# Products for the row maxima on 64 rows each, an item's first scores beside the next item's differences

**Profile.** How to read it: one execution, slowest core, us unless ns; L and a number is a source line. 1 busy time by engine, 2 the same in 40 slices (tenths; PEclk the granted TensorE clock), 3 DMA queues, 4 the chain that set the end, 5 groups by cost and what they waited for, 6 DMA issues and landing times.

```text
span 1041.3 us, 18534 instructions
## 1 busy us (share of the span) xinstructions
PE 739.0 (71%) x6361; PEld 408.9 (39%) x6361; DVE 717.0 (69%) x2084; ACT 456.8 (44%) x940; POOL 330.6 (32%) x569
## 2 busy tenths in 40 slices
PE   5852895285288788788787887887887886544980
PEld 4742574142034343244343333343433434533760
DVE  3485211456888998998998889889988965681111
ACT  4310114555146566566565565564664664201120
POOL 3006002313434344444434444343443410032006
PEclk9955898587569999999999899898998998556995
DMA  9401202166600030030030210300300000002013
GB/s 269 152 1 39 68 20 74 29 207 168 138 1 1 2 66 2 2 65 2 18 49 2 49 18 2 65 2 2 66 2 1 2 2 1 1 23 76 20 28 81
DMA packets 43574, 47.18 MB, mean 45 GB/s; under 512 B 4525, under 2 KB 35093, under 8 KB 43350
## 3 DMA queue, kind: packets, MB, share of 16 engines
q1 hardware_dynamic: 41430, 41.75, 15.7%
q0 software_dynamic: 2048, 4.20, 1.3%
HBM read 25.78 MB, written 18.84 MB: 43 GB/s over the span
## 4 chain that ended last, share of the span: by engine, by line
DVE 41%; PE 24%; issue 10%; ACT 4%; POOL 2%; DMA 1%; SPq 1%; DVEq 0%; POOLq 0%; ACTq 0%; PEldq 0%
PE PS L932 22%; DVE top L1524 13%; DVE arena L1526 12%; DVE larger L1537 5%; DVE mh L1550 2%; POOL XN L596 1%; DVE arena L1382 1%; DVE arena L1384 1%; DVE mh L1553 1%; PE PS L963 1%; ACT arena L870 1%; DVE XN L1309 1%; ACT arena L820 1%; POOL XS L590 1%; DVE mx L1537 1%
## 5 line engine op out<-in xcount | busy, mean ns | idle before, releaser
L1524 DVE MAX8 top<-arena 128x8 f32<-128x1024 f32 (+7 forms) x256 | 194.2, 759 | 18.8 <-POOLq L635 9.1
L870 ACT ACTIVATE arena<-PS 128x512 f32<-128x512 f32 x288 | 169.2, 596 | 77.4 <-PE PS L932 76.0
L932 PE MATMUL PS<-arena 128*128 128x256 bf16 (+7 forms) x896 | 188.9, 291 | 1.9 <-DMA arena<-in_L_attn_a_W_k_dram 1.6
L1526 DVE MATCH_REPLACE8 arena<-top,arena 128x1024 f32<-128x1024 f32 (+7 forms) x256 | 189.8, 741 | 0.0
L878 ACT ACTIVATE GAIN<-PS 128x512 f32<-128x512 f32 (+4 forms) x176 | 91.4, 519 | 140.1 <-PE PS L932 136.7
L1537 DVE CUSTOM_DVE_ANT_0 larger<-PS,GAIN 128x512 bf16<-128x512 f32 (+7 forms) x256 | 109.3, 450 | 44.3 <-PE PS L932 39.3
L932 PE MATMUL PS<-arena,VA 128*9 128x128 f32 x2304 | 108.8, 275 | 15.0 <-ACT arena L870 9.0
L932 PE MATMUL PS<-ident_b,BIAS 128*128 128x512 bf16 x288 | 112.8, 392 | 2.3 <-ACT arena L870 2.3
L932 PEld LDWEIGHTS PS<-arena 128*128 128x128 bf16 (+1 forms) x896 | 87.3, 111 | 48.9 <-issue 8.4
L626 POOL TENSOR_SCALAR arena<-arena 128x1024 f32<-128x1024 f32 (+3 forms) x64 | 42.7, 668 | 180.7 <-ACT arena L861 175.4
L932 PE MATMUL PS<-BIASD,ident_b 128*128 128x512 bf16 (+7 forms) x256 | 72.0, 312 | 24.5 <-POOL BIASD L663 12.3
(11 more groups left out here) (163 smaller groups left out, 1249.1 us busy)
## 6 DMA issues: line engine op xcount, KB each, us to landing
arena<-stacks SPq DMA_DIRECT2D x32, 192.0 KB
big<-idx_by_pair SPq DMA_DIRECT2D x32, 128.0 KB, 2.8
stacks<-arena SPq DMA_DIRECT2D x8, 384.0 KB, 2.9
XS<-arena SPq DMA_DIRECT2D x1, 2112.0 KB, 18.7
W1s<-in_L_ffn_W_dram SPq DMA_DIRECT2D x1, 2048.0 KB, 9.6
idx_by_pair<-big SPq DMA_DIRECT2D x4, 512.0 KB, 3.1
stacks<-arena SPq DMA_DIRECT2D x8, 256.0 KB, 3.2
arena<-XS SPq DMA_DIRECT2D x14, 128.0 KB, 2.3
```

Of the source, the lines that this page charges most:

```text
L870: act.activation(PROB[n % 4], PS[:, 4 + n % 2, :], ACT.Exp, scale=HD ** -0.5).then_inc(prob_ready, 1)
L932: return pe.matmul(out_, lhsT, rhs, start=start, stop=stop, skip_group_check=True)
L1524: dve.max(top8[:, :], kv).then_inc(top_step, 1)
L1526: dve.match_replace(kv, top8[:, :], kv, TAKEN).then_inc(top_step, 1)
```

**Timings so far.**

- time, median of 3 runs: 1043.04 us (1036.42 to 1044.06)
- the profiled execution: its time, its span: 1043.51 us, 1041.3 us
- PE busy (TensorE matmuls): 739.0 us, 71%
- DVE busy (VectorE): 717.0 us, 69%
- ACT busy (ScalarE): 456.8 us, 44%
- POOL busy (GpSimd): 330.6 us, 32%
- mean granted TensorE clock: 0.853

**Task.**

```python
def _gsa_forward(x, W_Iq, W_Ik, W_Iw, gate_bias, head_importance_bias, W_q, W_k, W_v, W_gv, W_go, W_o):
    ...
    q_I = (x @ W_Iq.T).reshape(B, T, HI, D_IDX)
    k_I = (x @ W_Ik.T).reshape(B, T, HI, D_IDX)
    ...
    match_logits = jnp.einsum('bqhd,bkhd->bhqk', q_I, k_I)
    match_logits = match_logits + gate_bias[None, :, None, None]
    match_gate = jax.nn.sigmoid(match_logits)
    ...
    k_t = jnp.clip(jnp.floor(K_BASE * var_t / 1.0), K_MIN, K_MAX).astype(jnp.int32)
    ...
    _, top_idx = jax.lax.top_k(imp_sel, k_limit)
    ...
    bias = jnp.where(sel, jnp.array(0.0, q.dtype), min_val)
    scores = jnp.einsum('bhqd,bhkd->bhqk', q, k) / jnp.sqrt(jnp.array(hd, q.dtype)) + bias
    attn = jax.nn.softmax(scores, axis=-1)
    o = jnp.einsum('bhqk,bhkd->bhqd', attn, v)
    o = jnp.transpose(o, (0, 2, 1, 3)).reshape(B, T, C)
    g_o = jax.nn.sigmoid(x @ W_go.T)
    return o * g_o @ W_o.T
...
x = L0_attn_a_x
x = x + _L0_attn_a_ref(_layernorm(x, axis=-1), ...)
x = x + _L0_ffn_ref(_layernorm(x, axis=-1), ...)
x = x + _L0_attn_b_ref(_layernorm(x, axis=-1), ...)
x = x + _L0_ffn_ref(_layernorm(x, axis=-1), ...)
return x
```

**Change tried.** The heads of a two-head item now have the same parity: (0, 2) and (1, 3) in place of (0, 1) and (2, 3). In units of more than one item the products of queries and keys use only the 64 rows of their head; masks still use all 128. The order on TensorE changes too: the masks of item i, then the masks of the differences of item i + 1, then in turn a product of item i and a product of the differences of item i + 1, which has the other half of the rows and the other bank. Before, the differences of item i + 1 came after the scores of the slot. Units with one item of four heads keep 128 rows.

```diff
--- before.py
+++ after.py
@@ -72,7 +72,7 @@
     half = P * (qt + 1) // 2
     n = min(512 // half, HPI)
     n = n if n != 3 else 2
-    return [(h, n, half) for h in range(0, HPI, n)]
+    return [(tuple(range(h, HPI, HPI // n)), half) for h in range(HPI // n)]
 
 
 MX_BASE = [0]
@@ -869,13 +869,13 @@
                     act.wait_ge(pv_step, HPI * (n - 3))
                 act.activation(PROB[n % 4], PS[:, 4 + n % 2, :], ACT.Exp, scale=HD ** -0.5).then_inc(prob_ready, 1)
 
-            def gain(j, i, h0, nh, half):
+            def gain(j, i, heads, half):
 
                 n = MX_BASE[j] + i
                 act.wait_ge(step_ready, n + 1)
                 if n >= 2:
                     act.wait_ge(mx_read, n - 1)
-                act.activation(GAIN[n % 2][:, 0:nh * half], PS[:, 3, 0:nh * half], ACT.Relu).then_inc(gain_ready, 1)
+                act.activation(GAIN[n % 2][:, 0:len(heads) * half], PS[:, 3, 0:len(heads) * half], ACT.Relu).then_inc(gain_ready, 1)
 
             def take_output(j):
                 act.wait_ge(pv_step, HPI * KB_BASE[j + 1])
@@ -1153,37 +1153,51 @@
                     ins = mm(PS[:, half, 0:n], IQ[s][rows, qt * P:(qt + 1) * P], IK[s][rows, n * half:n * (half + 1)])
                 ins.then_inc(ld_ready, 1)
 
-            def step_up(j, i, h0, nh, half):
-
-                pair, qt = UNITS[j]
-                s, q0, nb = pair % 2, qt * P, qt + 1
-                n = MX_BASE[j] + i
+            def stacked_rows(heads, h):
+
+                return slice(64 * (h % 2), 64 * (h % 2) + 64) if len(heads) < HPI else slice(0, P)
+
+            def evens(v):
+                return v.rearrange("p (b h t) -> p b h t", h=2, t=64)[:, :, 0, :]
+
+            def step_masks(j, i, heads, half):
+
                 if i == 0:
                     pe.wait_ge(biasd_ready, j + 1)
                     if j % QT == 0:
-                        pe.wait_ge(staged_qkv[s], 16 * QKV_DMAS * loads(pair))
-                if n >= 1:
-                    pe.wait_ge(gain_ready, n)
-                for h in range(h0, h0 + nh):
-                    o_ = PS[:, 3, (h - h0) * half:(h - h0 + 1) * half]
-                    mm(o_, ident_b[:, :], BIASD[j % 2][:, 0:half], True, False)
-                    ins = mm(o_, QS[s][:, h // 2, h % 2, q0:q0 + P], KD[s][:, h // 2, 0:half], False, True)
-                ins.then_inc(step_ready, 1)
-
-            def first(j, i, h0, nh, half):
+                        pe.wait_ge(staged_qkv[UNITS[j][0] % 2], 16 * QKV_DMAS * loads(UNITS[j][0]))
+                if MX_BASE[j] + i >= 1:
+                    pe.wait_ge(gain_ready, MX_BASE[j] + i)
+                for k in range(len(heads)):
+                    mm(PS[:, 3, k * half:(k + 1) * half], ident_b[:, :], BIASD[j % 2][:, 0:half], True, False)
+
+            def step_product(j, i, heads, half, k):
 
                 pair, qt = UNITS[j]
-                s, q0, nb = pair % 2, qt * P, qt + 1
-                n = MX_BASE[j] + i
-                if n >= 1:
-                    pe.wait_ge(mx_read, n)
-                even = BIAS[j % BIASES][:, 0:2 * half].rearrange("p (b h t) -> p b h t", h=2, t=64)[:, :, 0, :]
-                for h in range(h0, h0 + nh):
-                    keys = KS[s][:, h // 2, 0:2 * half].rearrange("p (b h t) -> p b h t", h=2, t=64)[:, :, 0, :]
-                    o_ = PS[:, 2, (h - h0) * half:(h - h0 + 1) * half].rearrange("p (b t) -> p b t", t=64)
-                    mm(o_, ident_b[:, :], even, True, False)
-                    ins = mm(o_, QS[s][:, h // 2, h % 2, q0:q0 + P], keys, False, True)
-                ins.then_inc(first_ready, 1)
+                s, h = pair % 2, heads[k]
+                r = stacked_rows(heads, h)
+                ins = mm(PS[:, 3, k * half:(k + 1) * half], QS[s][r, h // 2, h % 2, qt * P:qt * P + P],
+                         KD[s][r, h // 2, 0:half], False, True)
+                if k == len(heads) - 1:
+                    ins.then_inc(step_ready, 1)
+
+            def first_masks(j, i, heads, half):
+
+                if MX_BASE[j] + i >= 1:
+                    pe.wait_ge(mx_read, MX_BASE[j] + i)
+                for k in range(len(heads)):
+                    mm(PS[:, 2, k * half:(k + 1) * half].rearrange("p (b t) -> p b t", t=64), ident_b[:, :],
+                       evens(BIAS[j % BIASES][:, 0:2 * half]), True, False)
+
+            def first_product(j, i, heads, half, k):
+
+                pair, qt = UNITS[j]
+                s, h = pair % 2, heads[k]
+                r = stacked_rows(heads, h)
+                ins = mm(PS[:, 2, k * half:(k + 1) * half].rearrange("p (b t) -> p b t", t=64),
+                         QS[s][r, h // 2, h % 2, qt * P:qt * P + P], evens(KS[s][r, h // 2, 0:2 * half]), False, True)
+                if k == len(heads) - 1:
+                    ins.then_inc(first_ready, 1)
 
             def max_rows(j):
 
@@ -1241,16 +1255,22 @@
                 for r in range(SLOTS8):
                     due = share(items, 6, r)
                     if due and due[0][0] == 0:
-                        step_up(m, 0, *items[0][1])
+                        step_masks(m, 0, *items[0][1])
+                        for k in range(len(items[0][1][0])):
+                            step_product(m, 0, *items[0][1], k)
                     for i, item in due:
-                        first(m, i, *item)
+                        ahead = i + 1 < len(items)
+                        first_masks(m, i, *item)
+                        if ahead:
+                            step_masks(m, i + 1, *items[i + 1][1])
+                        for k in range(len(item[0])):
+                            first_product(m, i, *item, k)
+                            if ahead:
+                                step_product(m, i + 1, *items[i + 1][1], k)
                     for kb in share(blocks, SLOTS8, r):
                         scores(u, kb)
                         if kb >= 2:
                             values(u, kb - 2)
-                    for i, item in due:
-                        if i + 1 < len(items):
-                            step_up(m, i + 1, *items[i + 1][1])
                     if r == 0 and 0 <= j - LAG_ROWS < NU:
                         max_rows(j - LAG_ROWS)
                     if r == 4 and 0 <= j - LAG_OUT:
@@ -1525,15 +1545,15 @@
                 else:
                     dve.match_replace(kv, top8[:, :], kv, TAKEN).then_inc(top_step, 1)
 
-            def row_max(j, i, h0, nh, half):
+            def row_max(j, i, heads, half):
 
                 n = MX_BASE[j] + i
                 dve.wait_ge(first_ready, n + 1)
                 dve.wait_ge(gain_ready, n + 1)
                 if i == 0 and j >= 1:
                     dve.wait_ge(mx_step, 2 * j)
-                for h in range(h0, h0 + nh):
-                    cols = slice((h - h0) * half, (h - h0 + 1) * half)
+                for k, h in enumerate(heads):
+                    cols = slice(k * half, (k + 1) * half)
                     ins = dve.tensor_tensor_reduce(larger[:, cols], PS[:, 2, cols], GAIN[n % 2][:, cols], 1.0, FUTURE,
                                                    ALU.add, ALU.max, mx[:, h:h + 1])
                 ins.then_inc(mx_read, 1)
```

**Forecast.** It took VectorE as busiest in the sparse attention (91.7 of 100 us, TensorE 81.8), with two-item units bound by its searches. Terms: 1043 + 8 + 6 - 10 = 1047 us, 8 times in 10 between 1031 and 1062 us.

**After the run.**

| | before | after |
|---|---|---|
| time, median | 1043.55 us (1036.42 to 1047.98) | 1108.78 us (1104.16 to 1114.66) |
| span of the profiled execution | 1041.3 us | 1104.0 us |
| PE busy | 739.0 us | 783.0 us |
| DVE busy | 717.0 us | 726.1 us |
| mean granted TensorE clock | 0.853 | 0.817 |

The account below looks back on a forecast made before the run.

Parts of the forecast that it names:

- The delay at the second item: Second item of the 32 four-item units: one more mask matmul before its product, 0.17 to 0.21 us each, 6 us added.
- The delay at the first item: First item of the 32 four-item units: next item's masks wait for the gain before the product, 0.25 us each, 8 us added.
- two-item units were said not to move: Units with two items: bound by VectorE's long searches, so their time should not change.
- The 21 us that pairing was to save on TensorE: Item products and next step products run at once on two row halves: 2.6 us per pair, 21 us over 8 pairs.
- The 10 us expected back from VectorE's waits: Before the row maxima, mostly at the third item: perhaps a third of VectorE's 33.5 us wait comes back, 10 us.

**Why the prediction was wrong.**

It said 1047 us, 1031 to 1062; 1108.78 us was measured. The main cause is that the change makes TensorE late where VectorE waits for it: over the span VectorE's idle time ahead of the row maxima grew from 44.3 to 92.3 us, 48 of the 65 us that were lost. TensorE is late by the new order and by the switches between 128 and 64 rows, and it then also spends more of its time at the lower granted clock. A smaller part, some 7 us, is that VectorE's copies of the maxima and the subtractions behind them now more often stand behind an instruction of GpSimd.

Taken apart in the sequence order, rows, clock, the loss splits so. The order costs 25.7 us, measured with the clock held up (from 1033.7 to 1059.4 us, both with matmuls that feed nothing ahead of tile 7). The row switches add 4 to 8 us at the full clock, worked out from units at that clock. The rest, some 32 to 35 us, is more time at 1.2 GHz; 12.7 us of it went when such matmuls were put ahead of tile 7 in both kernels (the distance fell from 65.2 to 52.5 us). About half of the loss is thus the clock. Some 12 us of this come with the order alone (it cost 37.8 us without those matmuls and 25.7 with them), the rest with the 64 rows. The causes do not simply add: 64 rows in the old order took 1103.6 us, 60 us more than before, of which 0.6 us in each unit of tile 6 and 0.8 us in each of tile 4 at the full clock. Taken first, the switches would get a larger share.

**The delay at the second item was sized at 0.17 to 0.21 us; in tile 6 it was 0.96 us.** This is the step that failed in the order. The prediction counted one more mask matmul ahead of the item's product, and in tiles 7, 5 and 4 that is what came (0.22, 0.17 and 0.14 us, with all 128 rows and the clock held up). But that mask waits for the gain of the same item, and the prediction took this gain to be long ready, as in the trace before. In tile 6 the change itself made it late: TensorE now stops for the first item's gain before it forms that item's scores, so the attention scores of the slot start 1.9 to 2.0 us after the transposes instead of 0.88 us, ScalarE takes their exponential first, in its fixed order, and the second gain only then. With the new order and full rows, in a unit of tile 6 the mask of the item stood at 564.00, the next at 564.97, VectorE started at 565.55; before the change mask and start were 0.59 us apart, now 1.55 us. Taking the gain ahead of the exponential brought 0.74 us of tile 6 back, though the kernel's time did not fall (1115.35 us), as the clock fell further.

**The delay at the first item, 0.15 to 0.5 us, did not show with the order alone.** There, with the clock held up, VectorE's wait before the first row maximum is at most 0.1 us longer than before in any of the four tiles: the search beside it covers the delay. With 64 rows as well it is 0.29 us in tile 5, 0.05 in tile 6 and 0.18 more than before in tile 4, at the full clock. The sum added 14 us for the two items, and with the order alone VectorE's waits grew by 12 us at the full clock. That these are close is luck: the 8 us of the first item did not come, and tile 6 alone made up for them.

**There was no term for VectorE and GpSimd getting in each other's way, and two-item units were said not to move.** Tile 2 went from 10.03 to 10.59 us (10.78 with the order alone), tile 3 from 10.17 to 9.86 us at the full clock. At the full clock VectorE never waits for TensorE there. With the order alone its copy of the maxima (128x4) began just behind an instruction of GpSimd instead of just ahead of it in tiles 4 and 2, and took 0.95 and 0.73 us instead of 0.18 us; in tile 3 it took 0.42 instead of 0.57 us. Over all tiles this made 12 of the 25.7 us of the order. In the changed kernel the copies took 0.69 us in tile 4 and 0.53 us in tile 2.

**There was no term for the change between 128 and 64 rows.** The masks still use all rows and the products half, so every product or pair of products is entered and left by a switch. For 448 columns, matmuls follow each other after 0.19 us before the change and after 0.28 to 0.29 us across a switch; for 512 columns at 1.2 GHz after 0.40 to 0.43 us and 0.53 to 0.57 us. The 21 us that pairing was to save on TensorE were sized without this: a pair of 448 columns saves 0.19 us and its two switches take 0.20 us. A unit of four items pairs three times, saving 0.57 us, and switches ten times, costing 1.0 us. The mechanism that the prediction counted on is real (the two products start 0.01 us apart) and worth nothing at this size. The Trainium skill (TensorEngine Tiling (Array Packing), Key Properties) states that a change of tiling mode drains TensorE. These gaps agree with it.

**There was no term for the clock.** Tile 7 follows a wait on TensorE of 3.55 to 3.70 us before and 3.35 to 3.71 us after; its unit took 11.03 us at a clock of 0.69 before and 13.67 us at 0.53 after. With TensorE kept at work in that wait it took 10.0 us at 1.00 in the changed kernel in five of seven units, 10.38 us on average. How dear a low clock is, a unit of tile 6 shows with 64 rows in the old order: 9.29 us at 1.00, 13.26 us at 0.58. The 10 us expected back from VectorE's waits never came; between 330 and 850 us these waits doubled, from 33.5 to 69.4 us.

What stays open is why the clock falls more with 64 rows. It fell although TensorE was not less busy: in a tile-6 unit at the full clock, with 64 rows in the old order, its matmuls are recorded as busy for 7.89 of 9.29 us, against 6.51 of 8.66 before. The gaps at the switches or the half-used array may both be at work; no run here tells them apart. The 4 to 8 us and the 32 to 35 us are worked out, not measured by a run of their own, and so is the part of the copies, and the clock's share depends on the stretches that happened to fall to 1.2 GHz in one trace.

**What to carry to other kernels.**

Pair half-row products only where what stands beside them uses the same rows: count the switches, at 0.10 us each here, against the columns that run at once. When a wait on one engine is moved ahead of work that feeds another, follow that work to the next wait for the same engine: here a stop for one gain made the next gain late through the fixed order of ScalarE. Before moving work on an engine whose clock is granted, look at which units already run at half clock; here tile 7, which did, lost 2.6 us a unit, more than any other. And where two units grow by the same instruction of VectorE taking longer, look at what GpSimd runs beside it: 0.2 us of timing decided between 0.18 and 0.95 us.

**What the hardware showed that was not expected.**

The granted clock fell in units of tile 6 that had the full clock before (to 0.79 on average, with 64 rows in the old order), though TensorE's matmuls were recorded as busy for more of such a unit at the full clock (7.89 of 9.29 us against 6.51 of 8.66). In the changed kernel tile 5 fell from 1.00 to 0.82. And 28 matmuls that feed nothing, ahead of one unit in eight, make the kernel before faster: 1033.73 us, ratio 0.9913 (0.9891 to 0.9934), with the unit of tile 7 at 9.50 us instead of 11.03.

A copy of 128x4 elements on VectorE took 0.18 us when it began 0.07 us ahead of a GpSimd instruction of 1.04 us, and 0.95 us when it began 0.13 us behind one; in the second case the two ended within 0.04 us of each other.
